# Moving the row-maximum matmuls ahead of the values matmuls in a causal attention loop

## Chip, cores and metric

The kernel runs on one core of one Trainium2 chip. The metric is device time in microseconds (us) of one execution, the median of several runs. Times of single instructions and stretches come from the hardware profiler's record of one execution.

## The reference

Four layers work on x of 2048 tokens by 128 features, each as x = x + f(layernorm(x)): a state-space mixer, an attention layer with a mixture of experts behind it, a second state-space layer and a gated network. The change lies in the attention, which computes for 16 heads of 8 features, with a causal mask over all 2048 tokens:

```
scores = q @ k.T / sqrt(8);  scores = where(causal, scores, min)
attn   = softmax(scores, axis=-1)
out    = (attn @ v).reshape(S, 128) @ Wo + bo
```

## The kernel before

Each engine has its own program, and semaphores order them. The attention stage of TensorE is `attention_pe`. The queries are cut in 4 blocks b of 512, the heads in 4 groups of 4; a pair (b, group) is an item, `ITEMS[k]`, k = 0 to 15, so items 4b to 4b+3 belong to block b. An item has 2(b+1) steps; a step covers 256 keys (two key tiles of 128) for the 4 heads of the group. I call half of a step, two heads' scores and one key tile's values, a half-step.

Three kinds of work interleave on TensorE in an item:

- **Scores** (`scores_pe`, L1192; L1195 adds the causal mask on the diagonal). One call per head: two matmuls, keys by 512 queries, into one of two pairs of PSUM banks (0-1, 2-3). ScalarE (`probs_act`, L1206) takes the exponential of both into SBUF. A call waits for the exponential two calls back. On the diagonal, the last two steps of an item, scores and values cover fewer queries.
- **Values** (`values_pe`, L1222). Per key tile and step one call: four matmuls of 32 columns, one per head, accumulated in bank 7. It waits for all four exponentials of its step and runs one step behind the scores. At the end of an item ScalarE copies bank 7 out (L1292).
- **Maxima** (`mx_pe`, L1122, with the mask at L1125). The softmax needs each query's maximum over its keys before the exponentials. For item k+2 the scores are computed once more, in the other orientation, query tile by up to 512 keys: item k+2 has 16(b+1) such units, spread evenly over item k's steps by `unit_share(k, step)`. VectorE (`mx_dve`, L1134) reduces each bank to one column. Units of the diagonal block are 128 to 512 keys wide, the others 512. Items 14 and 15 have no units to compute.

The maxima use a ring of three PSUM banks, `ring_m` (banks 4 to 6): `take` makes TensorE wait until VectorE has read the fill three places back. The ring also serves, once per item at the end of step 0, the four transposes of the row maxima of the next item (`mrow_pe`, L1150), which VectorE turns to bf16 in two operations (`mrow_dve`, L1158 and L1160) and SP's DMA queue then writes into spare rows of the query operand, and, at the end of step 1, the transposes of the last item's output (`tail_pe`, L1237; each fourth item also L1244 and L1252).

With these widths a step has 8 units in items 0, 1, 4, 5, 8, 9, 12 and 13, 16 in items 2 and 3, 12 in items 6 and 7, and 10 or 11 in items 10 and 11.

```
n = fill_at[name]
if n >= 3:
    pe.wait_ge(*emptied(fills[n - 3]))
return ring_m[n % 3]
```

Of the kernel before, what the change touches and what calls it, by code (L numbers as in the profile page):

```python
# [95 lines left out]
def build(nc, a):  # L96
# [24 lines left out]
    with ctx:  # L121
# [679 lines left out]
        ITEMS = [(b, grp) for b in range(NB) for grp in range(4)]  # L801

        def units(k):

            b, grp = ITEMS[k]
            return [(b, 4 * grp + hh, i, c) for hh in range(4) for i in range(TPB) for c in range(b + 1)]
# [5 lines left out]
        def unit_share(k, step):  # L812

            steps = 2 * (ITEMS[k][0] + 1)
            if k + 2 >= len(ITEMS):
                return []
            n = len(units(k + 2))
            return list(range(n * step // steps, n * (step + 1) // steps))
# [209 lines left out]
        def route_at(table, k, step):  # L1028

            return table.get(LAST_STEPS * (k - 14) + step) if k >= 14 else None  # L1030
# [62 lines left out]
        def take(pe, *name):  # L1093

            if name in early.at:
                if early.at[name] == 0:
                    pe.wait_ge(S["y_done"], G)
                return early.take(pe, *name)
# [4 lines that stand above are left out]
# [12 lines left out]
        def mx_pe(pe, k, n):  # L1115
            b, h, i, c = units(k)[n]
            if n == 0 and k % 4 == 0:
                pe.wait_ge(parts_loaded[b % 2], LOADS * 16 * (b // 2 + 1))
            out = take(pe, "mx", k, n)
            w = BLK if c < b else (i + 1) * P  # L1120
            last = c == b
            ins = pe.matmul(out[:, 0:w], qa[:, b, h // 2, i * P:(i + 1) * P], kz[:, h // 8, c, h % 8, 0:w], start=True, stop=not last,  # L1122
                            skip_group_check=True)
            if last:
                ins = pe.matmul(out[:, w - P:w], maskneg[:, :], identb[:, :], start=False, stop=True, skip_group_check=True)  # L1125
            ins.then_inc(S["mx_filled"], 1)
# [19 lines left out]
        def mrow_pe(pe, k):  # L1146
            out = take(pe, "mrow", k)
            pe.wait_ge(S["mneg_done"], 2 * k + 2)
            for i in range(TPB):
                ins = pe.transpose(out[0:4, i * P:(i + 1) * P], mneg[:, k % 2, 4 * i:4 * i + 4], ident[:, :])  # L1150
            ins.then_inc(S["mrow_filled"], 1)
# [24 lines left out]
        def q_lo(b, kt):  # L1176

            r = max(0, kt - TPB * b)
            return r * P, r // 2 * 2 * P

        def scores_pe(pe, k, kp, hh):
            b, grp = ITEMS[k]
            h = 4 * grp + hh
            n = 4 * (step_base[k] + kp) + hh
            if n >= 2:
                pe.wait_ge(S["p_done"], n - 1)
            for j in range(2):
                kt = 2 * kp + j
                own, lo = q_lo(b, kt)
                out = bank[2 * (n % 2) + j]  # L1190
                diag = kt >= TPB * b
                ins = pe.matmul(out[:, lo:], kz[:, h // 8, kt // TPB, h % 8, kt % TPB * P:(kt % TPB + 1) * P], qa[:, b, h // 2, lo:],  # L1192
                                start=True, stop=not diag, skip_group_check=True)
                if diag:
                    ins = pe.matmul(out[:, own:own + P], identb[:, :], maskneg[:, :], start=False, stop=True, skip_group_check=True)  # L1195
            ins.then_inc(S["s_scores"], 1)
# [11 lines left out]
        def values_pe(pe, k, kp, j):  # L1208

            b, grp = ITEMS[k]  # L1210
            st = step_base[k] + kp
            pe.wait_ge(S["p_done"], 4 * st + 4)
            if kp == 0 and j == 0 and k >= 1:
                pe.wait_ge(S["o_copied"], k)
            if kp == 0 and j == 0:
                pe.wait_ge(S["v_done"], b + 1)
            out = bank[7]
            kt = 2 * kp + j
            own, _ = q_lo(b, kt)
            for hh in range(4):  # L1220
                at = kt * VW + (4 * grp + hh) * (HDA + 1)
                ins = pe.matmul(out[32 * hh:32 * hh + 32, own:], v9[:, at:at + 32], probs[:, st % 2, hh, j, own:],  # L1222
                                start=(kt == 0), stop=(kt == TPB * (b + 1) - 1), skip_group_check=True)
            if j == 1:
                ins.then_inc(S["pv_done"], 1)

        def tail_pe(pe, k):
            tail_tok_pe(pe, k)
            if k % 4 == 3:
                tail_back_pe(pe, k // 4)  # L1230
                tail_att_pe(pe, k // 4)
# [23 lines left out]
        def attention_pe(pe):  # L1255
            for k, (b, grp) in enumerate(ITEMS):
                steps = 2 * (b + 1)
                pe.wait_ge(m_loaded[k % 4], 8 * 16 * (k // 4 + 1))
                for step in range(steps):
                    share = unit_share(k, step)  # L1260
                    for half in range(2):
                        units_now = share[len(share) * half // 2:len(share) * (half + 1) // 2]
                        first, second = len(units_now) // 4, (len(units_now) + 1) // 2
                        scores_pe(pe, k, step, 2 * half)
                        for n in units_now[:first]:
                            mx_pe(pe, k + 2, n)
                        scores_pe(pe, k, step, 2 * half + 1)
                        for n in units_now[first:second]:
                            mx_pe(pe, k + 2, n)

                        if step:
                            values_pe(pe, k, step - 1, half)
                        elif k >= 1:
                            values_pe(pe, k - 1, 2 * ITEMS[k - 1][0] + 1, half)
                        for n in units_now[second:]:
                            mx_pe(pe, k + 2, n)
                    if step == 0 and 2 <= k + 1 < 16:
                        mrow_pe(pe, k + 1)
                    if step == 1 and k >= 1:
                        tail_pe(pe, k - 1)  # L1280
                    if route_at(ROUTE_PE, k, step):
                        route_pe(pe, *route_at(ROUTE_PE, k, step))
                    if (k, step) in PREP_PE:
                        prep_pe(pe, NB - 1, PREP_PE[k, step])
            for j in range(2):
                values_pe(pe, 15, 2 * NB - 1, j)
# [114 lines left out]
        def route_pe(pe, kind, b):  # L1401

            out = tail_take(pe, "route_" + kind, b)
            if kind == "x":
                if b >= 1:
                    pe.wait_ge(S["nx2_ready"], b)
                ln_pe(pe, 2 * NB + b, out)
            elif kind == "lg":
                if b == 0:
                    pe.wait_ge(S["in_moe"], 32)  # L1410
                pe.wait_ge(S["nx2_ready"], b + 1)
                for i in range(TPB):
                    ins = pe.matmul(out[:, i * NE:(i + 1) * NE], nx2f[:, i * P:(i + 1) * P], gw[:, :], start=True, stop=True)
                ins.then_inc(S["lg_filled"], 1)
            else:
                pe.wait_ge(S["gates_done"], b + 1)
                for i in range(TPB):
                    ins = pe.transpose(out[0:NE, i * P:(i + 1) * P], gates[:, i, :], ident[:, :])
                ins.then_inc(S["gT_filled"], 1)
# [311 lines left out]
        for k in range(NB * NS1):  # L1731
            b, n = divmod(k, NS1)
# [731 lines left out]
```

## Time and profile before

| | |
|---|---|
| median of 3 runs | 1320.71 us (1315.17, 1320.71, 1320.74) |
| profiled execution | 1315.17 us, its span 1313.4 us |
| TensorE busy | 1154.1 us (88%), 5716 matmuls |
| VectorE busy | 890.3 us (68%) |
| ScalarE busy | 741.0 us (56%) |
| mean granted TensorE clock | 0.960 of full speed |

The span is from the first to the last instruction of the profiled execution. PE is TensorE's matmuls and PEld its weight loads, which overlap them; DVE is VectorE, ACT ScalarE, POOL GpSimd. A matmul's end is modelled, so that the distance between two starts says more than its duration. The attention items run from about 240 us to 743 us.

### The profile page before, as it was taken

The page shows a single profiled execution, that of the slowest core. Times are in us where ns is not written, and L with a number is a line of the kernel's source. Part 1 is how long each engine was busy: PE and PEld are TensorE (multiplying, and loading weights), DVE is VectorE, ACT ScalarE, POOL GpSimd, SP SyncE. Part 2 cuts the span into 40 slices and gives each one's busy share as a digit, 9 for nine tenths or more (in the row PEclk, how much of TensorE's full clock was granted, in tenths as well). Part 3 has the DMA queues.
Part 4 walks back from the last instruction along what each step waited for, and adds up shares of the span by engine and source line. Part 5 has one row for each costly group of instructions (what it writes and reads, how often), then busy time and mean ns, then how long its engine had stood idle before and what let it go on. Part 6 is the DMA issues. An engine that isn't in the chain of part 4 may idle for free.

```text
span 1313.4 us, 15894 instructions
## 1 busy us (share of the span) xinstructions
PE 1154.1 (88%) x5716; PEld 592.9 (45%) x5776; DVE 890.3 (68%) x1676; ACT 741.0 (56%) x1100; POOL 282.7 (22%) x212
## 2 busy tenths in 40 slices
PE   4778877788999999989999999999978889779998
PEld 2444444443433333333333465565533334347776
DVE  4567765788899789988854263443549999964443
ACT  3656742444645565556678754445657676425554
POOL 3222332210000000000001010100059788840000
PEclk9779888899999999999999999999989999889999
DMA  2222157524200000000000121220123222200000
GB/s 96 65 65 65 51 115 119 96 46 92 34 1 2 1 2 1 2 2 0 2 17 18 65 70 49 72 73 32 41 96 115 89 104 89 96 1 1 8 8 17
DMA packets 52112, 62.98 MB, mean 48 GB/s; under 512 B 7865, under 2 KB 42305, under 8 KB 49985
## 3 DMA queue, kind: packets, MB, share of 16 engines
q1 hardware_dynamic: 52032, 61.95, 17.6%
q8 instruction: 46, 0.75, 0.3%
q14 instruction: 34, 0.27, 0.1%
HBM read 51.05 MB, written 4.46 MB: 42 GB/s over the span
## 4 chain that ended last, share of the span: by engine, by line
PE 51%; DVE 16%; POOL 8%; ACT 6%; issue 5%; DMA 2%; SPq 1%; DVEq 0%; POOLq 0%; ACTq 0%
DVE mx L1134 8%; PE psum L1512 8%; PE psum L1222 8%; PE psum L1122 6%; PE psum L1192 6%; POOL drive L1940 6%; PE psum L385 5%; PE psum L387 5%; PE psum L386 5%; DVE hst L1962 2%; ACT probs L1206 2%; PE psum L1125 1%; ACT psum L1900 1%; PE psum L1195 1%; DMA kz<-qk_part_rows 1%
## 5 line engine op out<-in xcount | busy, mean ns | idle before, releaser
L1206 ACT ACTIVATE probs<-psum 128x1024 f32<-128x1024 f32 (+1 forms) x320 | 284.4, 938 | 201.7 <-PE psum L1192 100.6
L1134 DVE TENSOR_REDUCE mx<-psum 128x1 f32<-128x512 f32 (+3 forms) x640 | 347.2, 602 | 48.6 <-PE psum L1122 33.0
L1122 PE MATMUL psum<-kz,qa 128*128 128x512 bf16 (+3 forms) x598 | 189.1, 353 | 26.3 <-DVE mx L1134 13.1
L1192 PE MATMUL psum<-qa,kz 128*128 128x512 bf16 (+1 forms) x622 | 179.1, 360 | 8.7 <-ACT probs L1206 3.2
L1530 DVE TENSOR_TENSOR hid<-hid,gate_bc 128x1024 f32<-128x1024 f32 x64 | 78.9, 1241 | 106.7 <-ACT hid L1522 105.0
L1222 PE MATMUL psum<-probs,v 128*32 128x512 f32 (+3 forms) x1280 | 149.9, 541 | 0.7 <-ACT probs L1206 0.2
L1940 POOL TENSOR_TENSOR drive<-du,b_bc 128x1024 f32<-128x1024 f32 x64 | 148.7, 2359 | 1.4 <-issue 1.4
L1891 PE MATMUL psum<-hst,ident 128*128 128x512 f32 x256 | 123.9, 630 | 19.9 <-DVE u L1980 14.1
L1122 PEld LDWEIGHTS psum<-kz,qa 128*128 128x128 bf16 x640 | 55.4, 98 | 176.5 <-DVE mx L1134 124.1
L1522 ACT ACTIVATE hid<-psum,cols 128x512 f32<-128x512 f32 x128 | 84.7, 689 | 75.6 <-PE psum L387 75.3
L1962 DVE TENSOR_TENSOR_SCAN hst<-psum,hlast,drive 128x512 f32<-128x512 f32 x96 | 115.1, 1261 | 9.1 <-ACT psum L1900 5.0
L1512 PE MATMUL psum<-hid,ew_raw 128*128 128x512 f32 x256 | 115.4, 594 | 0.0
L1900 ACT ACTIVATE psum<-delta 128x1024 f32<-128x1024 f32 x64 | 65.7, 1026 | 54.5 <-DVE hst L1962 54.4
L1891 PEld LDWEIGHTS psum<-hst,ident 128*128 128x128 f32 x256 | 49.8, 201 | 88.7 <-issue 71.0
L1192 PEld LDWEIGHTS psum<-qa,kz 128*128 128x128 bf16 x640 | 58.6, 99 | 65.2 <-ACT probs L1206 27.1
L1677 POOL MEMSET lower<- 128x64 f32 x1 | 0.2, 152 | 393.8 <-PE psum L1195 393.8
L1512 PEld LDWEIGHTS psum<-hid,ew_raw 128*128 128x128 f32 x256 | 48.0, 189 | 51.5 <-issue 46.2
L643 DVE TENSOR_TENSOR fh_lo<-fh,fh_hi 128x512 fp32r<-128x512 f32 x48 | 32.1, 689 | 56.4 <-ACT fh_hi L2152 56.4
L385 PE MATMUL psum<-fh_hi,fw_lo 128*128 128x512 f32 x144 | 57.2, 397 | 5.8 <-DVE fh_lo L643 5.6
L385 PE MATMUL psum<-nx_hi,ew_lo 128*128 128x512 f32 x128 | 61.3, 479 | 1.0 <-ACT o_sb L1292 1.0
L1125 PE MATMUL psum<-identb,maskneg 128*128 128x128 bf16 x256 | 57.1, 225 | 0.6 <-DVE mx L1134 0.2
L380 PE MATMUL psum<-ident,xn 128*128 128x128 f32 x80 | 15.6, 329 | 47.5 <-DVE xn L367 30.0
(284 smaller groups left out, 1803.4 us busy)
## 6 DMA issues: line engine op xcount, KB each, us to landing
b_bc<-b_rows SPq DMA_DIRECT2D x16, 1024.0 KB, 4.6
cs_bc<-cs_rows SPq DMA_DIRECT2D x16, 512.0 KB, 6.3
gate_bc<-gate_rows SPq DMA_DIRECT2D x32, 256.0 KB, 3.1
ew_raw<-experts_dram SPq DMA_DIRECT2D x8, 512.0 KB, 3.6
qk_part_rows<-qk_parts SPq DMA_DIRECT2D x8, 384.0 KB, 2.6
qa<-qk_part_rows SPq DMA_DIRECT2D x48, 64.0 KB
kz<-qk_part_rows SPq DMA_DIRECT2D x96, 32.0 KB
fw_raw<-net_dram SPq DMA_DIRECT2D x11, 256.0 KB, 2.7
```

Of the source, the lines that this page charges most:

```text
L385: pe.matmul(out, w[1], x[0], start=start, stop=False, skip_group_check=True)
L1122: ins = pe.matmul(out[:, 0:w], qa[:, b, h // 2, i * P:(i + 1) * P], kz[:, h // 8, c, h % 8, 0:w], start=True, stop=not last, skip_group_ch ...
L1134: dve.tensor_reduce(mx[:, 4 * i + h % 4, c:c + 1], fill_bank("mx", k, n)[:, 0:w], AX.X, ALU.max).then_inc(S["mx_read"], 1)
L1192: ins = pe.matmul(out[:, lo:], kz[:, h // 8, kt // TPB, h % 8, kt % TPB * P:(kt % TPB + 1) * P], qa[:, b, h // 2, lo:], start=True, stop=n ...
L1206: act.activation(probs[:, st % 2, hh, :, lo:], s_pair[n % 2][:, :, lo:], ACT.Exp, scale=SCALE).then_inc(S["p_done"], 1)
L1222: ins = pe.matmul(out[32 * hh:32 * hh + 32, own:], v9[:, at:at + 32], probs[:, st % 2, hh, j, own:], start=(kt == 0), stop=(kt == TPB * (b ...
L1512: ins = pe.matmul(bank[b][:, :], ew_raw[e % EW_SLOTS][:, FC + m, :], hid[:, n % HID_SLOTS, m, :], start=False, stop=(n == block_end[b] and ...
L1522: act.activation(hid[:, n % HID_SLOTS, m, :], moe_fill.bank("hid", n, m)[:, :], ACT.Gelu, bias=C("fc1_b", FC * e + m)).then_inc(S["gelu_do ...
L1530: dve.tensor_tensor(part, part, gate_bc[n % G_SLOTS][:, :].unsqueeze(1).broadcast_to([P, FC // 2, BLK]), ALU.mult).then_inc(S["hid_gated"], 1)
L1891: ins = pe.matmul(bank[j][:, :], ident[:, :], hst[:, (NS1 * b + n) % HBUF, j, :], start=(n == 0), stop=(n == NS1 - 1))
L1940: pool.tensor_tensor(drive[:, k % DRIVE_SLOTS, :, :], du[:, b % 2, :, :], rows.unsqueeze(1).broadcast_to([P, 2, BLK]), ALU.mult).then_inc( ...
L1962: ins = dve.tensor_tensor_scan(hst[:, k % HBUF, j, :], decay[k % 2][:, j, :], drive[:, k % DRIVE_SLOTS, j, :], init, ALU.mult, ALU.add)
```

## The change

Only the order in which `attention_pe` issues its work changes. Within each half-step the units were laid out as a quarter behind the first scores call, a quarter behind the second, and the other half behind the values call (of four units one, one and two; of five one, two and two; of six one, two and three). After the change a quarter of the step's units follows each of the four scores calls, all of a half-step's units ahead of its values call, and the values call is the last work of the half-step.

```diff
                 for step in range(steps):
-                    share = unit_share(k, step)
-                    for half in range(2):
-                        units_now = share[len(share) * half // 2:len(share) * (half + 1) // 2]
-                        first, second = len(units_now) // 4, (len(units_now) + 1) // 2
-                        scores_pe(pe, k, step, 2 * half)
-                        for n in units_now[:first]:
+                    for hh in range(4):
+                        scores_pe(pe, k, step, hh)
+                        share = unit_share(k, step)
+                        for n in share[len(share) * hh // 4:len(share) * (hh + 1) // 4]:
                             mx_pe(pe, k + 2, n)
-                        scores_pe(pe, k, step, 2 * half + 1)
-                        for n in units_now[first:second]:
-                            mx_pe(pe, k + 2, n)
-
-                        if step:
-                            values_pe(pe, k, step - 1, half)
-                        elif k >= 1:
-                            values_pe(pe, k - 1, 2 * ITEMS[k - 1][0] + 1, half)
-                        for n in units_now[second:]:
-                            mx_pe(pe, k + 2, n)
+
+                        if step and hh % 2:
+                            values_pe(pe, k, step - 1, hh // 2)
+                        elif k >= 1 and hh % 2:
+                            values_pe(pe, k - 1, 2 * ITEMS[k - 1][0] + 1, hh // 2)
                     if step == 0 and 2 <= k + 1 < 16:
                         mrow_pe(pe, k + 1)
```

The units themselves, their order among each other, the ring, the semaphores and the programs of the other engines stay as they are.

## Rows read from the trace of the kernel before

**Rows 1.** The page: busy time by engine, and the chain that ended last, by engine.
```profile
PE 1154.1 (88%) x5716; PEld 592.9 (45%) x5776; DVE 890.3 (68%) x1676; ACT 741.0 (56%) x1100; POOL 282.7 (22%) x212
...
PE 51%; DVE 16%; POOL 8%; ACT 6%; issue 5%; DMA 2%; SPq 1%; DVEq 0%; POOLq 0%; ACTq 0%
```
**Rows 2.** By window (length; PE, PEld, DVE, ACT, POOL busy; clock; DMA): items 2, 7, 9, 10, 13.
```profile
277.35:297.15 19.80, 16.25 (x118) 7.12 (x120) 18.35 (x39) 6.86 (x10) 0.00 (x0) 1.00 0.25 44
394.32:423.54 29.22, 26.61 (x180) 10.72 (x185) 27.40 (x54) 14.51 (x19) 0.00 (x0) 1.00 0.01 1
462.45:496.77 34.32, 33.37 (x229) 12.86 (x230) 29.50 (x56) 22.16 (x26) 0.00 (x0) 1.00 0.01 1
496.77:537.44 40.67, 37.93 (x244) 14.31 (x248) 38.33 (x71) 22.22 (x26) 0.00 (x0) 1.00 0.01 1
626.47:670.82 44.35, 43.08 (x286) 15.81 (x292) 35.44 (x65) 29.78 (x34) 0.44 (x2) 1.00 0.01 1
```
**Rows 3.** The same view for L1134 alone (VectorE busy), items 2, 7, 10.
```profile
277.35:297.15 19.80, 16.44 (x33) 1.00 0.25 44
394.32:423.54 29.22, 25.45 (x48) 1.00 0.01 1
496.77:537.44 40.67, 36.24 (x65) 1.00 0.01 1
```
**Rows 4.** Timeline of a light half-step, in item 12: start, duration, instruction.
```profile
597.60 1.07 PE L1222 MATMUL psum<-probs,v 128*32 128x512 f32 x8
598.60 0.60 PE L1122 MATMUL psum<-kz,qa 128*128 128x512 bf16 x2
599.03 2.48 DVE L1134 TENSOR_REDUCE mx<-psum 128x1 f32<-128x512 f32 x4 [0.48 <-PE psum L1122]
...
599.53 0.38 PE L1122 MATMUL psum<-kz,qa 128*128 128x512 bf16 x1
...
599.74 0.59 PE L1192 MATMUL psum<-qa,kz 128*128 128x512 bf16 x2
...
600.18 0.38 PE L1122 MATMUL psum<-kz,qa 128*128 128x512 bf16 x1
...
600.49 1.07 PE L1222 MATMUL psum<-probs,v 128*32 128x512 f32 x8
```
**Rows 5.** Timeline of a heavy half-step, in item 10.
```profile
524.84 3.01 DVE L1134 TENSOR_REDUCE mx<-psum 128x1 f32<-128x512 f32 x6 [0.24 <-PE psum L1122]
...
525.59 0.39 PE L1122 MATMUL psum<-kz,qa 128*128 128x512 bf16 x1
...
526.66 1.07 PE L1222 MATMUL psum<-probs,v 128*32 128x512 f32 x8
...
528.08 4.76 DVE L1134 TENSOR_REDUCE mx<-psum 128x1 f32<-128x512 f32 x8 [0.23 <-PE psum L1122]
```
**Rows 6.** Timeline around row-maximum transposes: a narrow values call, then item 11's transposes.
```profile
461.33 0.43 PE L1222 MATMUL psum<-probs,v 128*32 128x128 f32 x8
...
461.69 0.60 PE L1122 MATMUL psum<-kz,qa 128*128 128x512 bf16 x2
...
537.67 0.60 PE L1150 MATMUL psum<-ident,mneg 128*4 128x128 f32 x4
...
538.74 0.67 DVE L1158 CAST mrow<-psum 4x512 bf16<-4x512 f32 x1
...
539.44 0.68 DVE L1160 TENSOR_TENSOR mrow<-psum,mrow 4x512 bf16<-4x512 f32 x1
...
540.17 0.39 PE L1122 MATMUL psum<-kz,qa 128*128 128x512 bf16 x1 [0.60 <-DVE mrow L1160]
```
**Rows 7.** Waits from 240 to 750 us: who waited for whom, total, times, longest.
```profile
PEld psum L1222 <- ACT probs L1206: 7.7, 31, 0.8
```
**Rows 8.** Busy time by window around two chains of output transposes.
```profile
429.90:436.00 6.10, 4.12 (x17) 2.90 (x18) 2.46 (x6) 0.74 (x1) 0.00 (x0) 0.72 0.01 1
585.40:588.50 3.10, 2.17 (x14) 1.68 (x16) 1.11 (x2) 0.00 (x0) 0.00 (x0) 1.00 0.02 5
```

## The prediction

> **What bounds the kernel now.** I read the page first [rows 1]: TensorE is busy 88% of the span and the chain that ended last runs 51% on TensorE and 16% on VectorE; so two engines share the path. In the attention stage these are the matmuls of scores, values and maxima (L1192, L1222, L1122) and the VectorE reduction that reads a row maximum out of PSUM (L1134); what the change reorders lies between them. I then cut the attention stage into its items with the windows view, from one copy of the output bank to the next [rows 2]. The reader is to see two kinds of item. In a light item (k = 9, 13: 34.32 and 44.35 us, four maxima in each half of a step) TensorE is busy 97% of the time and VectorE 80 to 86%: TensorE sets the pace. In a heavy item (k = 2, 7, 10 shown, and 3, 6, 11 likewise; five to eight maxima per half) VectorE is busy 93 to 94% and TensorE 82 to 94%: VectorE sets it, and its idle time (1.45 us in k = 2, 1.82 in k = 7, 2.34 in k = 10) is all there is to lose or gain. The last two items have no maxima, and the change leaves their order alone.
>
> Then I read one light half-step in the timeline [rows 4]. From one values call to the next it takes 2.89 us (597.60 to 600.49), and this is TensorE's own work: values 1.00, a pair of scores matmuls 0.43, a maximum 0.21, 0.31 from the last maximum to the values call. A maximum is read 0.43 after its matmul starts (598.60 to 599.03). In a heavy item [rows 5] the ring of three PSUM banks shows: the read that starts at 524.84 frees its bank for the matmul at 525.59, 0.75 later; a read takes 0.557 on the average (36.24 us for 65 in item 10 [rows 3]). The values call starts at 526.66, the maximum behind it is read at 528.08, and VectorE has idled 0.23: three full banks almost cover a values call, and nothing more.
>
> **The change part by part.** No instruction is added or removed, no semaphore and no bank. Within a half-step with u maxima the order goes from scores, u/4, scores, u/4, values, u/2 to scores, u/2, scores, u/2, values. So half the maxima move from behind the values call to before it, and a values call is now always followed by a scores call (or by the transposes that end a step) before VectorE gets anything. TensorE takes its work in order; a maximum that waits for its bank holds up everything behind it, scores and values too, and with them ScalarE. ScalarE itself is busy 22.22 of 40.67 us in item 10 [rows 2], so it has cover of some 1.5 us per half-step, and I cost later scores at nothing there. SP's queue and the DMAs keep their order; the row-maximum DMAs of an item go out in the item before it, tens of us ahead.
>
> Heavy items. Let T be the start of the last maximum of a half-step, which has waited for its bank. By the 0.75 its predecessor three places back began to be read at T-0.75, so VectorE is free at T-0.75+4x0.557 = T+1.48. Before the change the next maximum starts at T+0.31+1.00 and can be read 0.43 later, T+1.74: idle 0.26, as seen (0.23). After it, a scores pair is in between: T+2.17, idle 0.69. Then I go through the half-steps of an item. Values calls on the diagonal are narrower (0.36 us at 128 columns [rows 6], 1.00 at 512, so about 0.57 and 0.78 between), scores on it take 0.54 or 0.33 instead of 0.43. The idle of a half-step is 0.31 + values + scores + 0.43 - 1.48. In items 10, 11 (12 half-steps) that is 0.26 behind each of the first two, narrow ones (behind the second stand the row-maximum transposes, whose reader starts 1.07 later), 0.69 four times, 0.59 three times, 0.80 twice and 0.47 for the last: 7.1, and with 0.3 of small gaps 7.4 against 2.34 now: +5.1 each, +10.2. In items 6, 7 a read takes 0.530 (25.45 us for 48 [rows 3]), so VectorE is free at T+1.37; the 8 half-steps give 0.37, 0.37, 0.80, 0.70, 0.91, 0.70, 0.70 and 0.58, together 5.1, with the gaps 5.4 against 1.82: +3.6 each, +7.2. In items 2, 3 (4 half-steps, two of them narrow, reads of 16.44 us for 33 [rows 3]) 2.5+0.3 against 1.45: +1.4 each, +2.8. Heavy sum: +20.2.
>
> Light items. From the values call, the first maximum of the new order starts 1.00+0.43 later, the fourth could start 0.21+0.21+0.43+0.21 = 1.06 after the first, but needs the first one's bank, free 0.43+0.75 = 1.18 after its start. Stall: about 0.11. Before, the maxima were spread and none of the four waited ([rows 4] leave TensorE no gap). There are 72 such half-steps in k = 4, 5, 8, 9, 12, 13; six have the next term instead, and of the other 66 about a fifth begin with a narrow read on the diagonal that frees its bank in time (an estimate), so 53 x 0.11: +5.8. VectorE, free for 14 to 20% of a light item, makes no difference.
>
> The row-maximum transposes (L1150) at the end of step 0. They take a bank of the same ring, and VectorE spends 538.74 to 540.12 on the two conversions (1.38 us), 1.07 after the transposes begin at 537.67 [rows 6]; the maximum at 540.17 has waited 0.60 for them. That is in a heavy item. In a light one, before, two maxima stood ahead of the transposes and two behind them until the next values call, so the third one came late enough to find its bank free. After, a values call stands ahead and four maxima come before the next one; the third needs the bank of the transposes. Counted from the narrow values call: transposes at 0.36, conversions 1.43 to 2.81, third maximum 2.86 instead of 2.09, fourth one 0.75 after the first one's read begins at 2.8: 3.55; values 3.86 against 2.62 without the stall. +1.2, less the 0.1 counted above: +1.1 in each of six light items: +6.6. In heavy items VectorE's sum already has it.
>
> Sum: 20.2+5.8+6.6 = 33 us. The attention stage stands ahead of the expert stage on TensorE, so each us goes through to the end. The profiled execution took 1315.17 (span 1313.4 and 1.8 around it); 1315.2+33 = 1348. The other two runs of before lie 5.5 us higher, which makes the median 1320.71, and on that level the sum is 1353. I take 1348, the profile's own, since the wait seen before (0.23 where the formula gives 0.26) says that the sum is rather high.
>
> Bounds of the two estimated terms. The idle after values and scores is nowhere seen in before. From below: 0, if the banks cover it after all (before, idle behind a values call was 0.23). From above: with no bank full at all behind the values call, the whole of 1.00+0.43 would be added to each of the some 30 heavy half-steps with a full values call: 1.43 x 30 = 43 us. I take 0.43 because the two bracketing rows (0.23 behind values alone [rows 5], and 0.43 for a pair of scores [rows 4]) just add. The light stall lies between 0 and a whole read, 0.56; I take the 0.11 because all its parts are rows of this very item.
>
> **The rivals.**
> *Faster: values stop waiting for exponentials.* A values call needs the four exponentials of the step before. In the new order it comes 0.21 to 0.43 later in its half. The waits view has 7.7 us of weight loads for values waiting on ScalarE [rows 7]; if these were real stalls of TensorE and the bank stalls stayed away, the time would be 1315.2-7.7 = 1307.5. It decides only if the stall per heavy half-step stays under 7.7/48 = 0.16. Against it: they are 0.25 each (7.7/31) and of weight loads alone, and the light half-step spends the 0.31 ahead of its values call with no such wait in it. 7 in 100.
> *No change: the maxima early keep VectorE fed.* If VectorE, handed more before the values call, has its gaps moved and not lengthened, all stays within 6.6 us. For it: VectorE still has the same work and 14 to 20% spare in light items. Against it: in heavy items only three banks can be full whatever the order. 1315 to 1321; 9 in 100.
> *Half the loss: only one of the two kinds of item pays* (the heavy ones alone, 1315.2+20.2 = 1335, or the light ones alone, 1315.2+12.4 = 1328). 14 in 100.
> *More: the clock falls.* In the chain of transposes at 429.9 the granted clock was 0.72 for 6.10 us, at 585.4 with the same work 1.00 [rows 8]: short idle stretches sometimes cost. At 0.72 some 56% of the stretch runs at 1.2 GHz, 1.7 us lost. If every one of the 14 stalls behind row-maximum transposes did this: +24, to 1372. 6 in 100. The Trainium skill, TensorE: Matmul & The Clock Gate (Why this matters for your kernels), says that an idle gap between bursts of matmuls brings the array back to half clock; by that rule the case would be met where gaps grow, and the trace agrees at one of two places only.
>
> **How the numbers follow.** The forecast mechanism with all three terms has 64 in 100, with a range of its own of 1338 to 1360. With half the loss (14) and more (6) slower by over 0.5% (6.6 us, about what a measurement of this kernel can tell from no change) is 84; within 9; faster 7. The range leaves out the faster rival, most of the unchanged one and the far end of the clock rival: 1326 to 1364.
>
> **What would show it.** The item windows, cut at the output copies: items 10 and 11 about 45.5 us with VectorE idle 7, items 6 and 7 about 33.2, light items 9 and 13 longer by 2.2 and 2.5, items 14 and 15 the same. In the timeline of a heavy item VectorE idles 0.6 to 0.7 before the first read behind each full values call. Behind each row-maximum transpose TensorE stands about 0.8 at L1122, released by L1160, then again for a bank. The prediction is wrong if VectorE's idle in item 10 stays under 4 us, if the light items do not move, or if the granted clock falls below 1.00 in items that have it now.

## The result and the profile after

| | before | after |
|---|---|---|
| median | 1319.24 us (4 runs, 1315.17 to 1320.74) | 1339.64 us (4 runs, 1336.0 to 1341.3) |
| ratio after/before, with its 95% interval | | 1.0161 [1.0141, 1.0180], +21.2 us |
| profiled execution, span | 1315.17, 1313.4 | 1340.04, 1338.3 |
| attention stage, first to last output copy | 481.78 | 504.51 |

The changed kernel is slower, by 21 us of the 33 forecast (21.2 by the ratio, 20.4 between the medians, 24.9 between the two profiled executions). Of these 24.9, 22.7 lie between the first and the last output copy of the attention stage. The stretch before the first copy is 2.5 longer, with its order hardly changed; it lay anywhere from 261 to 269 us in the profiles of this study, so nothing is read from it. The rest agrees within 0.4 us.

The page after, busy time by engine and the chain that ended last. VectorE's share of the chain has gone from 16 to 18% with its busy time the same; TensorE's has gone up too, as [rows 1] give 51%. PE's count in [rows 1] is lower because some matmul records are missing there, so the PE sums of the two traces aren't compared.
```profile
PE 1172.8 (88%) x5776; PEld 590.3 (44%) x5776; DVE 890.2 (67%) x1676; ACT 745.3 (56%) x1100; POOL 282.6 (21%) x212
...
PE 53%; DVE 18%; POOL 8%; ACT 6%; issue 5%; DVEq 0%; POOLq 0%; ACTq 0%
```
The item windows after, items 2, 7, 9, 10, 13, with the columns of [rows 2].
```profile
282.35:302.26 19.91, 16.00 (x122) 7.32 (x121) 18.48 (x39) 7.08 (x10) 0.00 (x0) 1.00 0.26 41
403.23:433.16 29.93, 27.13 (x180) 10.35 (x179) 26.33 (x52) 14.93 (x17) 0.00 (x0) 1.00 0.01 1
473.71:510.47 36.76, 35.60 (x236) 13.23 (x235) 29.85 (x58) 22.50 (x26) 0.00 (x0) 1.00 0.01 1
510.47:555.49 45.02, 41.06 (x250) 14.48 (x249) 38.31 (x72) 22.76 (x26) 0.00 (x0) 1.00 0.01 1
649.80:696.08 46.28, 45.29 (x292) 15.25 (x289) 35.07 (x65) 30.01 (x34) 0.44 (x2) 1.00 0.01 1
```
Against [rows 2], item 10 went from 40.67 to 45.02 and item 13 from 44.35 to 46.28. Item 10's VectorE idle (length less busy) went from 2.34 to 6.71. Item 7 barely lengthened (29.22 to 29.93), since a copy that ends an item now falls earlier or later beside its neighbours' work (this window holds 52 operations of VectorE, before 54), but VectorE's idle in it doubled, from 1.82 to 3.60; by block of four items, which is free of that, items 1 to 3 grew by 1.1, 4 to 7 by 6.0, 8 to 11 by 12.2, and 12 and 13 by 3.4. Items 14 and 15, without maxima, kept their time.

The timeline of a heavy half-step after, in item 10: start, duration, instruction, idle time before it and its releaser.
```profile
529.30 0.39 PE L1122 MATMUL psum<-kz,qa 128*128 128x512 bf16 x1 [0.31 <-DVE mx L1134]
529.62 1.07 PE L1222 MATMUL psum<-probs,v 128*32 128x512 f32 x8
530.62 0.60 PE L1192 MATMUL psum<-qa,kz 128*128 128x512 bf16 x2
531.06 0.59 PE L1122 MATMUL psum<-kz,qa 128*128 128x512 bf16 x2
531.48 2.22 DVE L1134 TENSOR_REDUCE mx<-psum 128x1 f32<-128x512 f32 x4 [0.84 <-PE psum L1122]
```
The last maximum starts at T = 529.30, having waited for its bank. Values and scores follow without a break, and VectorE gets its next bank at 531.48, T+2.18 (the forecast had T+2.17; in [rows 5], with T 0.31 ahead of the values call, it is 528.08 - 526.35 = 1.73). It has stood idle 0.84, where [rows 5] show 0.23.

VectorE alone in item 6 and the first read of item 7. Each row is a run of reads, with the idle time before it.
```profile
377.22 3.55 DVE L1134 TENSOR_REDUCE mx<-psum 128x1 f32<-128x512 f32 x6 [0.68 <-PE psum L1122]
381.10 0.26 DVE L1317 RECIPROCAL rden<-psum 128x16 f32<-128x16 f32 x1 [0.33 <-PE psum L1237]
...
381.86 3.01 DVE L1134 TENSOR_REDUCE mx<-psum 128x1 f32<-128x512 f32 x6 [0.17 <-PE psum L1122]
385.66 3.55 DVE L1134 TENSOR_REDUCE mx<-psum 128x1 f32<-128x512 f32 x6 [0.79 <-PE psum L1122]
389.60 3.02 DVE L1134 TENSOR_REDUCE mx<-psum 128x1 f32<-128x512 f32 x6 [0.40 <-PE psum L1122]
393.19 3.55 DVE L1134 TENSOR_REDUCE mx<-psum 128x1 f32<-128x512 f32 x6 [0.57 <-PE psum L1122]
396.77 0.20 DVE L1142 TENSOR_REDUCE mneg<-mx 128x16 f32<-128x48 f32 x1
397.01 0.17 DVE L1144 TENSOR_SCALAR mneg<-mneg 128x16 f32<-128x16 f32 x1
397.29 2.08 DVE L1134 TENSOR_REDUCE mx<-psum 128x1 f32<-128x512 f32 x4
```
Not every half-step pays alike. The gap is 0.68 and 0.79 behind full values calls, 0.40 and 0.57 where the scores behind them are the narrowest of the diagonal, 0.33 and 0.17 around the two operations of the output (L1317 and L1320), and none at the end of the item, where two small operations (0.20 and 0.17) fill it. In item 10 the gaps behind full calls are 0.50 to 0.84; the smallest of them:
```profile
527.95 2.68 DVE L1134 TENSOR_REDUCE mx<-psum 128x1 f32<-128x512 f32 x5 [0.50 <-PE psum L1122]
```

The timeline around the row-maximum transposes at the start of item 13, and the light half-step behind them.
```profile
649.21 0.43 PE L1222 MATMUL psum<-probs,v 128*32 128x128 f32 x8
...
649.57 0.60 PE L1150 MATMUL psum<-ident,mneg 128*4 128x128 f32 x4
...
650.32 0.67 DVE L1158 CAST mrow<-psum 4x512 bf16<-4x512 f32 x1
...
651.03 0.68 DVE L1160 TENSOR_TENSOR mrow<-psum,mrow 4x512 bf16<-4x512 f32 x1
...
651.76 0.39 PE L1122 MATMUL psum<-kz,qa 128*128 128x512 bf16 x1 [0.31 <-DVE mrow L1160]
...
652.36 0.34 PE L1122 MATMUL psum<-kz,qa 128*128 128x384 bf16 x1 [0.21 <-DVE mx L1134]
...
652.68 1.06 PE L1222 MATMUL psum<-probs,v 128*32 128x512 f32 x8
...
655.28 0.10 PEld L1122 LDWEIGHTS psum<-kz,qa 128*128 128x128 bf16 x1 [0.41 <-DVE mx L1134]
...
655.66 0.64 PE L1222 MATMUL psum<-probs,v 128*32 128x512 f32 x4
```
Values to values takes 3.47 across the transposes (649.21 to 652.68; forecast 3.86, without the stall 2.62). The half-step behind takes 2.98 (652.68 to 655.66) against 2.89 in [rows 4], with the wait for a bank on the last maximum's weight load (655.28): 0.09 longer, forecast 0.11. That is one half-step of item 13 against one of item 12.

The waits after, 240 to 775 us: total, times, longest.
```profile
PEld psum L1122 <- DVE mx L1134: 81.8, 185, 2.1
...
DVE mx L1134 <- PE psum L1122: 49.6, 81, 1.1
...
PE psum L1122 <- DVE mx L1134: 21.6, 74, 1.8
PEld psum L1222 <- ACT probs L1206: 14.6, 62, 0.8
...
PE psum L1122 <- DVE mrow L1160: 6.2, 12, 1.0
```
VectorE waits more for TensorE's matmuls, 49.6 us against 33.0 in the same view of the kernel before, and the matmuls of the maxima more for VectorE's reads, 21.6 against 11.1, and for the conversions, 6.2 in 12 waits against 3.8 in 6. The weight loads of the maxima, which overlap other matmuls, wait less for the reads: 81.8 against 118.6.

### The profile page after: what moved, and what is told of

Read it like the earlier page. It is cut to its first block, busy times and chain, and to the rows that moved or that the text cites. A ratio compares the mean times of both kernels' runs of the same rounds, so it can differ in the third digit from the quotient of the medians.

```text
span 1338.3 us, 15954 instructions
## 1 busy us (share of the span) xinstructions
PE 1172.8 (88%) x5776; PEld 590.3 (44%) x5776; DVE 890.2 (67%) x1676; ACT 745.3 (56%) x1100; POOL 282.6 (21%) x212
## 4 chain that ended last, share of the span: by engine, by line
PE 53%; DVE 18%; POOL 8%; ACT 6%; issue 5%; DVEq 0%; POOLq 0%; ACTq 0%
DVE mx L1134 9%; PE psum L1222 8%; PE psum L1505 8%; PE psum L1192 7%; PE psum L1122 6%; POOL drive L1933 6%; PE psum L385 5%; PE psum L387 5%; PE psum L386 5%; DVE hst L1955 2%; ACT probs L1206 2%; ACT psum L1893 1%; PE psum L521 1%; PE psum L1195 1%; PE psum L1237 1%
## 5 line engine op out<-in xcount | busy, mean ns | idle before, releaser
L1206 ACT ACTIVATE probs<-psum 128x1024 f32<-128x1024 f32 (+1 forms) x320 | 288.5, 938 | 215.5 <-PE psum L1195 107.2
L1134 DVE TENSOR_REDUCE mx<-psum 128x1 f32<-128x512 f32 (+3 forms) x640 | 345.3, 602 | 63.9 <-PE psum L1122 49.6
L1122 PE MATMUL psum<-kz,qa 128*128 128x512 bf16 (+3 forms) x640 | 193.3, 354 | 36.5 <-DVE mx L1134 22.7
L1192 PE MATMUL psum<-qa,kz 128*128 128x512 bf16 (+1 forms) x640 | 184.7, 363 | 4.8 <-ACT probs L1206 2.5
L1884 PE MATMUL psum<-hst,ident 128*128 128x512 f32 x256 | 122.8, 625 | 20.4 <-DVE u L1973 14.1
L1122 PEld LDWEIGHTS psum<-kz,qa 128*128 128x128 bf16 x640 | 60.9, 98 | 139.3 <-DVE mx L1134 85.9
L1192 PEld LDWEIGHTS psum<-qa,kz 128*128 128x128 bf16 x640 | 54.7, 98 | 129.7 <-ACT probs L1206 63.3
```

The lines of the kernel that those rows point to most:

```text
L1134: dve.tensor_reduce(mx[:, 4 * i + h % 4, c:c + 1], fill_bank("mx", k, n)[:, 0:w], AX.X, ALU.max).then_inc(S["mx_read"], 1)
L1206: act.activation(probs[:, st % 2, hh, :, lo:], s_pair[n % 2][:, :, lo:], ACT.Exp, scale=SCALE).then_inc(S["p_done"], 1)
L1884: ins = pe.matmul(bank[j][:, :], ident[:, :], hst[:, (NS1 * b + n) % HBUF, j, :], start=(n == 0), stop=(n == NS1 - 1))
```

## The experiments

Theory A, in all of them, is the forecast's: values and scores back to back outlast three full banks, so VectorE runs dry in heavy items; in light ones TensorE waits for a bank. Experiments 1 to 4, 5 to 8 and 9 to 11 ran in three rounds, each on a chip of its own with runs of the kernel before beside them (medians 1319.40, 1318.21 and 1317.66 us); every ratio is against those of its round, with its 95% interval. Stage is from the first to the last output copy of the profiled execution (481.78 before).

### 1 and 2: the change in the heavy items alone, in the light items alone

```diff
+if k in (2, 3, 6, 7, 10, 11):      # experiment 2: not in
+    mid = len(share) * (2 * half + 1) // 4 - len(share) * half // 2
+    first, second = mid, len(units_now)
```


> The new order in the heavy items only (k = 2, 3, 6, 7, 10, 11), the old one elsewhere. Theory A (VectorE runs dry behind a values call with a scores call directly behind it): VectorE's idle time in items 10 and 11 about 6.6 us as in the changed kernel, light items as before, the time about 12 us above before, 1331. Rival B (a values call that stands behind all maxima of its half-step is late, and each half-step pays alike): 48 of 128 half-steps, so 8 us above before, 1327. Rival C (clock): no change of the item windows at a granted clock of 1.00.

> The new order in the light items only. Theory A: the fourth maximum of each half-step waits for its bank by about 0.1 us and the third one behind the row-maximum transposes by about 0.8; VectorE's idle time in items 10 and 11 as before (2.3 us); about 10 us above before, 1329, so that e1 and e2 add up to the whole change. Rival B: 80 of 128 half-steps, 12 to 13 us above before, 1332.

Heavy alone: 1332.37 us, ratio 1.0099 [1.0073, 1.0125], +13.1 us. Items 10, 12 and 13 of it:
```profile
509.02:554.01 44.99, 39.98 (x245) 14.45 (x249) 38.27 (x72) 22.76 (x25) 0.00 (x0) 1.00 0.01 1
597.38:647.86 50.48, 47.44 (x303) 17.98 (x305) 40.10 (x73) 30.02 (x35) 0.00 (x0) 0.97 0.01 1
647.86:692.21 44.35, 43.09 (x286) 15.80 (x292) 35.44 (x65) 29.78 (x35) 0.44 (x2) 1.00 0.01 1
```
Light alone: 1325.94 us, ratio 1.0059 [1.0036, 1.0082], +7.8 us (the medians are 6.5 apart). Items 10 and 13:
```profile
501.94:542.60 40.66, 37.92 (x244) 14.33 (x248) 38.33 (x71) 22.21 (x26) 0.00 (x0) 1.00 0.01 1
633.77:680.04 46.27, 44.48 (x286) 15.24 (x289) 35.07 (x65) 30.00 (x35) 0.44 (x2) 1.00 0.01 1
```
Each part carries its own items and leaves the other's alone: item 10 takes 44.99 and 40.66 (40.67 before), item 13 44.35 and 46.27 (44.35 before). 13.1 and 7.8 add up to 20.9, against 21.2 for the whole change. So both kinds of item pay, and the rival of half the loss falls. Rival B, by which each half-step pays alike, has 8 us for the first and 12 to 13 for the second; the intervals are 9.6 to 16.5 and 4.7 to 10.8, so it fits neither. Rival C, the clock, falls with item 10 at 1.00 and 44.99. Item 12 of the first, whose order is unchanged, took 50.48 at clock 0.97, where before it took 49.08 at 1.00; that 1.4 is no part of the change.

### 3 and 4: which neighbours matter

Half the maxima stay behind the values call in either. In experiment 3 the second scores call comes right behind it, in experiment 4 the two scores calls stand together and values have maxima on both sides. Read from one values call to the next, experiment 3 has the order of the change itself (values, scores, u/2, scores, u/2): only the place of the values call in the loop is another, and with it the ends of steps and items.
```
experiment 3: scores, u/2, values, scores, u/2
experiment 4: scores, scores, u/2, values, u/2
```


> Half-step: scores, u/2 maxima, values, scores, u/2 maxima. Only half of the maxima stand ahead of the values call, as in the kernel before, but values and scores are still back to back. Theory A: heavy items as in the changed kernel (VectorE idle 6 to 7 us in item 10), light items as before since no fourth maximum stands on a first one's bank; 12 us above before, 1331. Rival B: as before, 1319.

> Half-step: scores, scores, u/2 maxima, values, u/2 maxima. The same pieces as e3, but the two scores calls are together (0.86 us) and the values call (1.00 us) has maxima on both sides. Theory A: neither gap outlasts three full banks (0.86 is less than a values call), so VectorE's idle in item 10 stays at 2 to 3 us and the time is that of before, 1319, within 4. Rival B: as before too, 1319; e3 against e4 is what tells A from B. If both are at 1331 it is neither.

Experiment 3: 1335.84 us, 1.0137 [1.0122, 1.0152]. Experiment 4: 1317.92, 0.9988 [0.9973, 1.0004]. Item 10 of 3, then VectorE in it:
```profile
507.65:550.50 42.85, 39.51 (x246) 14.00 (x249) 38.25 (x71) 23.20 (x26) 0.00 (x0) 1.00 0.01 1
```
```profile
519.00 3.28 DVE L1134 TENSOR_REDUCE mx<-psum 128x1 f32<-128x256 f32 x6 [0.63 <-PE psum L1125]
...
532.83 3.68 DVE L1134 TENSOR_REDUCE mx<-psum 128x1 f32<-128x512 f32 x6 [0.69 <-PE psum L1122]
...
540.06 3.28 DVE L1134 TENSOR_REDUCE mx<-psum 128x1 f32<-128x256 f32 x6 [0.31 <-PE psum L1125]
543.60 1.89 DVE L1134 TENSOR_REDUCE mx<-psum 128x1 f32<-128x512 f32 x3 [0.26 <-PE psum L1122]
```
Item 10 of 4, then its timeline around a values call:
```profile
503.81:544.82 41.01, 37.94 (x243) 14.56 (x248) 38.61 (x71) 22.05 (x27) 0.00 (x0) 1.00 0.01 1
```
```profile
527.10 3.04 DVE L1134 TENSOR_REDUCE mx<-psum 128x1 f32<-128x512 f32 x5 [0.23 <-PE psum L1122]
...
527.43 1.07 PE L1222 MATMUL psum<-probs,v 128*32 128x512 f32 x8
```
Values with scores behind them bring gaps of 0.63 and 0.69 again, and the time of rival B for experiment 3, 1319, is refuted. As its cycle is the change's own, this confirms the loss rather than explains it. Scores behind scores bring no such gaps (idle in item 10 2.40, before 2.34), as theory A says. But experiment 4 also keeps half of the maxima behind the values call; that the neighbours matter, and not the number of maxima ahead of the values call, is shown by experiment 6.

Two things in experiment 3 came out otherwise than expected. Its light items 4, 5, 8, 9 and 13 lengthened by 0.5 to 1.4, and item 12 by 3.5 at a clock of 0.97, where I expected nothing: with the cycle of the change, the light stall had to be there. And item 10 idles 4.60, not 6 to 7; single gaps are shorter at its end (0.31, 0.26). I have no tested cause for that size, nor for items 1 to 3, which grew by 3.9 together (1.1 in the change). Items 14 and 15 grew by 0.47 and 1.19; values stand between the scores calls there, and the matmuls of values wait for exponentials 5.1 us in the whole attention stage (0.2 in the kernel before).

### 5 and 9: which step of a light item carries the transposes' stall

The change in the light items alone, as in experiment 2, with one half-step left in the old order: in experiment 5 the one ahead of the transposes, in experiment 9 the one behind them.
```diff
+if k not in (2, 3, 6, 7, 10, 11) and not (step == 0 and half == 1):   # experiment 5
+if k not in (2, 3, 6, 7, 10, 11) and not (step == 1 and half == 0):   # experiment 9
```


> As e2 (new order in the light items), but the second half of step 0, which ends with the row-maximum transposes, keeps the old order. It splits e2's cost. By the terms of the prediction 5.8 us of bank stalls stay and 6.6 go: 1325 for the first alone, item 13 about 1.3 us longer than before (e2: 1.92). Rival: the whole cost of the light items is the stall behind the transposes, and the time is that of before, 1319, item 13 as before.

> As e2 (new order in the light items), but the first half of step 1, the one right behind the row-maximum transposes, keeps the old order. In e5 the stall behind the transposes stayed, so it must come from the four maxima ahead of the next values call and not from the values call ahead of the transposes. If so, TensorE's waits for the conversions fall back from 12 to 6 in number and item 13 is 0.7 to 0.8 us shorter than in e2, that is 1.1 to 1.2 above before; the time 1323. Rival: the transposes cost nothing, and item 13 stays at 1.9 above before.

Experiment 5: 1334.54 us, 1.0115 [1.0081, 1.0149]. Experiment 9: 1324.73, 1.0055 [1.0034, 1.0077]. Item 13 of 5, then of 9:
```profile
642.76:689.17 46.41, 44.51 (x286) 15.24 (x289) 35.23 (x65) 30.02 (x35) 0.45 (x2) 1.00 0.01 1
```
```profile
635.89:681.50 45.61, 45.11 (x292) 15.22 (x289) 35.00 (x65) 30.05 (x35) 0.44 (x2) 1.00 0.01 1
```
Experiment 5 saves nothing and misses its forecast of 1325: item 13 takes 46.41 against 46.27 in experiment 2, and TensorE waits for the conversions 12 times as there (6 before). Between the profiled executions of the two experiments lie 10.6 us: 4.2 ahead of the first output copy, in the stretch from which nothing is read, 1.5 behind the last, and 5.0 in the stage. Of these about 3.5 are items 4 and 12 at a lower clock (0.94 and 0.97), and items 5, 8, 9 and 13 are longer by 0.28, 0.36, 0.34 and 0.14. Their conversions begin later: 1.14, 1.19, 1.19 and 0.87 us behind the transposes, where experiment 2 has 0.79, 0.71, 0.71 and 0.76. So a values call ahead of the transposes gives VectorE time to catch up and shortens the stall; maxima there lengthen it.

Experiment 9 brings item 13 to 45.61, and these waits to 7 in number:
```profile
PE psum L1122 <- DVE mrow L1160: 5.1, 7, 1.4
```
Item 13 is 1.26 above before, about as forecast (1.1 to 1.2). So it is the four maxima ahead of the next values call that run into the transposes' bank, not the values call ahead of the transposes. The stage fell from 490.54 in experiment 2 to 486.50: 4.0 us for the six light items, 0.7 each. By medians the two kernels differ by less than their intervals; here the profile's windows decide.

### 6: one maximum left behind each values call

```diff
+mid = len(share) * (2 * half + 1) // 4 - len(share) * half // 2
+first, second = mid, len(units_now)
+second = max(first, second - 1)
```


> The new order everywhere, but the last maximum of each half-step stands behind its values call. Theory A: one maximum between values and scores is enough to feed VectorE across both (idle 0.3 per half-step instead of 0.7), and spreads the ring; about 1322, item 10 within 1 us of before. Rival B (maxima ahead of the values call make it late): three quarters or more of the maxima are still ahead of it, so most of the loss stays, 1334.

1321.45 us, 1.0019 [1.0002, 1.0036]. Item 10:
```profile
504.81:545.93 41.12, 38.40 (x244) 14.40 (x248) 38.57 (x72) 22.73 (x26) 0.00 (x0) 1.00 0.01 1
```
One maximum between values and scores takes back nearly all of the loss: VectorE idles 2.55 in item 10, against 6.71 after the change, with all other maxima still ahead of the values call. Of the two explanations only theory A allows this; rival B had 1334. It is the experiment on which the cause in the heavy items rests, with 7 and 8.

### 7 and 8: VectorE's reads made short, in the order before and after

Both kernels leave out part of the maxima, so their output is not that of the reference: each reduction reads at most the first 256 of its bank's columns, so that a read is cheaper and nothing else changes.
```diff
-fill_bank("mx", k, n)[:, 0:w]
+fill_bank("mx", k, n)[:, 0:min(w, 256)]
```


> The kernel before, with the maxima's reductions reading at most 256 of 512 columns (this leaves out part of the maxima; the bank is freed sooner). VectorE then needs some 0.34 us a read and binds nowhere: TensorE's own pace in the heavy items, item 10 about 38 us, in all 8 to 14 us below before, 1308.

> The changed kernel with the same short reductions. Against e7 it shows what of the loss is VectorE's. Theory A: neither the gap behind values and scores nor the fourth maximum's bank matters any more, only the two conversions behind the row-maximum transposes (1.4 us) still do: e8 is about 7 us above e7, not 20. Rival B: the loss stays, e8 is 20 us above e7.

Old order: 1289.41 us, 0.9769 [0.9730, 0.9807]. New order: 1301.04, 0.9847 [0.9809, 0.9886]. Item 10, old order and then new:
```profile
477.73:515.20 37.47, 36.62 (x245) 14.56 (x248) 25.95 (x71) 22.20 (x26) 0.00 (x0) 1.00 0.01 1
```
```profile
489.38:527.29 37.91, 37.35 (x245) 14.72 (x249) 24.88 (x71) 22.68 (x26) 0.00 (x0) 1.00 0.01 1
```
With VectorE off the bound (busy 25.95 of 37.47) the change costs item 10 0.44 and no longer 4.35, and items 10 and 11 together 0.8 and no longer 8.2. The heavy part of the loss is thus a loss of VectorE's time. The stages are 454.24 and 462.90, 8.7 apart instead of 22.7, and the medians 11.6 apart, where about 7 was expected for the conversions alone; what the rest is made of is not shown. The forecast for the old order had item 10 right (38) and the whole wrong: 8 to 14 us below before, and it came out at 28.8. Of the 27.5 us by which the stage is shorter, 19.8 lie in the six heavy items: VectorE's reads cost them more than was thought, and this led to the last two experiments.

### 10 and 11: the old order, with the maxima dealt evenly over the items

An item computed the maxima of the item two ahead, so the counts jump where a new block begins. Here they form one stream, cut by a quota per item.
```diff
+QUOTA = [16, 16, 32, 32, 40, 40, 40, 40, 56, 56, 56, 56, 64, 64]   # experiment 10
+QUOTA = [20, 24, 26, 26, 40, 40, 40, 40, 56, 56, 56, 56, 64, 64]   # experiment 11
+unit_stream = [(k, n) for k in range(2, 16) for n in range(len(units(k)))]
...
+        lo, hi = QUOTA[k] * step // steps, QUOTA[k] * (step + 1) // steps
+        unit_parts[k, step] = unit_stream[at + lo:at + hi]
```
VectorE's two small operations on an item's maxima (L1142 and L1144 in the kernel before) come right behind the item's last read, and no longer at the end of the item in which it was read.


> The old order, but the maxima units are dealt out evenly over the four items of a block: 10 per step in items 4 to 7 (before 8, 8, 12, 12) and 9.3 in items 8 to 11 (before 8, 8, 10.7, 10.7), running up to an item ahead. Theory A (heavy items are VectorE's, light ones TensorE's, and each wastes the other's spare time): items 4 to 7 together 3 to 4 us shorter than before (109.0), items 8 to 11 2 to 3 us shorter (153.9), the time about 1313. Rival: the loss in heavy items is of the order in a half-step alone, and an even share gains nothing, 1319.

> As e10, and also the items of block 0 share more evenly: 10, 12, 13 and 13 units a step (before 8, 8, 16, 16). Theory A: another 2 to 4 us off items 0 to 3, the time about 1310. Rival: items 0 and 1 are held by the preparation of the last block that runs in them, the units come on top there, and nothing more is gained over e10.

1313.56 us, 0.9965 [0.9945, 0.9986], and 1309.61, 0.9939 [0.9918, 0.9960]. In experiment 10 items 4 to 7 take 107.07 us together (108.99 before; item 4 now had a clock of 0.94, about 1.8 us) and items 8 to 11 149.82 (153.85 before, where item 8 had 0.96, about 1.5). In experiment 11 items 1 to 3 take 49.27 against 54.02. With the clock taken out the gains are 3.7, 2.5 and 4.8 us, where 3 to 4, 2 to 3 and 2 to 4 were forecast. Items 2, 6 and 10 of experiment 11:
```profile
280.25:296.76 16.51, 14.54 (x112) 6.62 (x111) 15.38 (x33) 6.67 (x10) 0.00 (x0) 1.00 0.29 42
368.07:393.86 25.79, 24.48 (x174) 10.32 (x175) 23.99 (x47) 14.46 (x19) 0.00 (x0) 1.00 0.01 1
495.63:532.49 36.86, 36.20 (x239) 13.55 (x238) 33.83 (x63) 22.21 (x26) 0.00 (x0) 1.00 0.01 1
```
Item 10 takes 36.86 with VectorE busy 92% and TensorE 98%: what one item loses in TensorE's waiting its neighbour doesn't get back, so even shares win. The stage is 473.38, 8.4 shorter; this kernel is 0.6% faster than the kernel before, a small gain whose interval ends below 1, and faster than the changed one.

## Why the forecast was right, and where its sizes were off

**Direction and mechanism: right.** VectorE runs dry behind values and scores back to back: seen in the timeline (T+2.18 where T+2.17 was worked out), and shown by experiment 6 (one maximum between them takes it away) and 7 with 8 (gone when VectorE has time to spare), with 4 in agreement. The light items' stall for a bank was there and was additive to it (experiments 1 and 2). None of the forecast's signs of being wrong came: VectorE's idle in item 10 is 6.71, the light items moved, and no item lost clock.

**The number lies in the range with some luck.** 1348 was built on 1315.2, the lowest run of the kernel before, whose median is 1319.2. The loss of 21 us from 1315.2 would be 1336, inside the stated 1326 to 1364 but outside the mechanism's own 1338 to 1360, and next to the 1335 of a loss in the heavy items alone. It is the windows and experiments 1 and 2 that tell these apart, not the time.

**The heavy term: too large, 20.2 forecast and 13.1 measured** (experiment 1). By VectorE's idle time items 10 and 11 grew by 4.4 and 4.3 (forecast 5.1), 6 and 7 by 1.7 and 1.8 (3.6), 2 and 3 by 0 and 0.3 (1.4), together 12.4. The failed step is to count the idle formula in full for every half-step, as if VectorE had nothing else to do. Behind full values calls it holds roughly: 0.50 to 0.84 in item 10 for 0.59 to 0.80, 0.68 and 0.79 in item 6 for 0.80 and 0.91. It fails behind the narrow call ahead of the row-maximum transposes, where VectorE goes on to the two conversions; around the output's transposes, whose two operations take part of the gap (0.33 and 0.17 are left in item 6); behind the last call of an item, where the two operations of L1142 and L1144 fill it; and in item 6 where the scores are narrowest on the diagonal (0.40 and 0.57 for 0.70), for which no cause was tested; in item 10 the same place has 0.74 and 0.61 for 0.59. Short items consist mostly of such places: VectorE's idle in items 2 and 3 went from 1.45 and 1.36 to 1.43 and 1.62.

**The light bank stall: about right, 5.8 forecast.** The one half-step shown is 0.09 longer (0.11 forecast, from a 0.75 of item 10 and the rest of item 12). With most of the transposes' stall away, in experiment 9, the stage is 486.50 - 481.78 = 4.7 us longer than before, or 6.2 if the lower clock of item 8 in the kernel before (0.96, where these had 1.00, about 1.5 us) is taken out.

**The transposes' term: too large, 6.6 forecast and 4.0 measured** (experiments 2 and 9). Values to values across the transposes was 3.47 and not 3.86. TensorE stood 0.31 at the conversions, where 0.8 was forecast. Most of the difference is that the conversions begin 0.75 behind the transposes and not 1.07, the figure of [rows 6]. That figure belongs to the old order, in light items too: before, items 4, 5, 8 and 9 have 1.13 to 1.19, and only 12 and 13 0.79. Item 9 before:
```profile
462.13 0.60 PE L1150 MATMUL psum<-ident,mneg 128*4 128x128 f32 x4
...
463.32 0.67 DVE L1158 CAST mrow<-psum 4x512 bf16<-4x512 f32 x1
```
After the change it is 0.64 to 0.92 in items 1 to 13, light and heavy, now that a values call, and no longer maxima, stands ahead of the transposes; experiments 2 and 5 differ in this alone and show the same. The forecast counted that call on TensorE and not what it gives to VectorE. Its cause was half right: experiment 9 shows that the four maxima ahead of the next values call matter, and experiment 5 that the values call ahead of the transposes helps.

**Faster: refuted.** The waits of values' weight loads for exponentials did not go away but grew, from 7.7 [rows 7] to 14.6 us, and no time came back: every block of items with maxima lengthened. They are no stalls either, as they are covered: the matmuls of values and scores waited 3.4 us for exponentials before and 2.5 after, so costing later scores at nothing was right.

**No change, and half the loss: refuted.** The gaps did lengthen, and both kinds of item pay.

**The clock.** Not one item lost its granted clock to the change's small stalls: item 8 had 0.96 in both kernels and all other items 1.00 in both. TensorE stood 0.31 and then 0.21 us behind the transposes of item 13, and the windows of items 2, 7, 9, 10 and 13 after still show 1.00. The falls met in this study lie in items 4, 8 and 12, where the chain of output transposes runs [rows 8], come and go between kernels with the same order there, and cost 1.4 to 1.8 us each (item 12: 49.08 before, 50.48 in experiment 1). The Trainium skill, TensorE: Matmul & The Clock Gate (Why this matters for your kernels), ties a fall to half clock to idle gaps between bursts of matmuls longer than any in this stage. The forecast's last rival left that length out and so drew the rule too wide. The trace agrees for the gaps of the change: the longest idle of TensorE in the stage after is 1.45 us, in item 1, whose clock is 1.00. It does not agree at the chain of transposes: TensorE's longest idle in the stretch at 429.9 [rows 8] is 0.89 us, and the granted clock was 0.72. What brings the clock down there is not shown.

What stays open: the length of the stretch before the first copy from one profile to the next, the smaller gaps of experiment 3, the smaller gaps of item 6 on the diagonal, and what is left of the loss with short reads (8.7 us of stage).

## What to carry to other kernels

When two engines share a ring of buffers, ask of every order what the longest run of the feeding engine's other work is and whether the full buffers outlast it; here 1.0 us of values was covered by three banks of 0.56 us reads, 1.43 us of values and scores was not, and one maximum set between the two took the loss back. Work such a gap out for each place in the loop, for the ends of a loop can be filled with other work and then pay less, and take each duration from rows with the same work ahead of it. And look at how the load is dealt: the items where the other engine is the bound (93 to 94% busy) gain from handing work to neighbours where it has 14 to 20% to spare.

## What was not expected of the hardware

Reading at most 256 columns took VectorE's 640 reads at L1134 from 347.2 to 237.2 us of busy time (a mean of 602 and 407 ns in the page of either kernel), and the stage down by 27.5 us, more than the whole change cost. Half the columns is not half the time: in the kernel before a read of 512 columns has 682 ns and one of 256 has 413. The granted clock fell in stretches of unchanged order in some kernels and not in others, so a difference under 2 us in items 4, 8 and 12 says nothing without the clock column beside it.
